# Super tokens in column groups, one image's gate logits a slot later, and low halves of the hidden layer in two pieces

## The chip, the cores and the metric

One core of one Trainium2 chip runs one launch. The metric is device time in microseconds (us); the execution with a profile and the runs without one are of the same kernel.

## What is computed

The input is four images of 96 channels and 56 x 56 pixels. Each goes through two residual steps.

The first is super-token attention. The image is cut into 7 x 7 cells of 8 x 8 pixels. The layer norm over channels of each pixel is compared with the nine cell means around its cell, and a softmax over the nine gives its affinities. The pixels, weighted by their affinities and divided by the sums of those, make 49 super tokens. Attention with 8 heads runs over these, and each pixel gets back the nine super tokens around it, weighted by its affinities.

```python
aff = softmax(einsum('bnpc,bnck->bnpk', pix, sf9) * scale)          # nine cells around each pixel
sft = fold3(einsum('bnpc,bnpk->bnck', pix, aff)) / (fold3(aff.sum(2)) + 1e-12)
x = x + unfold_and_weight(attention(sft), aff)
h = gelu(einsum('bsd,edh->ebsh', layernorm(x), w1) + b1)             # 4 experts, 96 -> 384
x = x + einsum('bse,ebsd->bsd', top2_gates, einsum('ebsh,ehd->ebsd', h, w2) + b2)
```

The second is a mixture of four experts with two chosen by a gate, here computed for all four and weighted by gates that are zero for two of them.

## The kernel before, in words

A tile is 128 pixels, two cells; an image has 25 tiles (T), the last one half full, in 7 units of four tiles. The experts' part runs in slots: 25 an image (six units by four experts, and a last slot that does all four experts for the half tile), 100 in all. Each engine has its program for the slots written out by hand, and semaphores tie them.

In slot i TensorE does, in this order (L1537 to L1550): a side visit if the table has one (half 0), `first_layer(i + 2)` (L1445), `second_bias(i)` (L1431, its product is L1443), a side visit (half 1), `second_layer(i)` (L1470). The bias of slot i waits until VectorE has added slot i - 1 to the tokens, since all slots sum in one PSUM bank. The second layer is done in half precision in three parts: the high half of the hidden values times the high and the low half of the weights (L1490, 24 products), then the low half of the hidden values times the high half of the weights (L1495, 12 products). A few slots (`whole`, L122) use 32-bit products instead (L1482).

ScalarE makes the hidden values with Gelu (`hidden_full`, L794) and casts them to 16 bits (`hidden_high`, L802), two slots ahead. VectorE subtracts to get the low half (`low_part`, L1115, the operation is L1123), one slot ahead, into one of two buffers, and adds the expert, weighted by its gate, to the tokens (`add_expert`, L1126, four operations of L1139). In most slots the low half for the next slot comes ahead of the addition; in the slots that `adds_first` (L72) names, it comes after it. VectorE also normalises units of tokens for later slots (L1034), ahead of the addition in slots 3, 4, 8 and 10.

While the slots of image b run, the first step of image b + 1 is done in side visits. Their order is a table of slots and halves (`EARLY`, L328): the super tokens ("SFT") in four parts in slots 3, 4, 4 and 5, turned back ("SUPT") in slot 5, queries, scores, heads, projection and from slot 11 on the pixels ("PIX"). Each visit has a PSUM bank, all of those in the slots the bank SIDE, and a reader on ScalarE or VectorE that must be done before the next visit to the bank. Cell sums ("SF", L1279), logits ("LOG") of image b + 2 come in slots 18 to 22. Image 0's first step stands ahead of the slots, in an order of its own (`first`, L313) with a few idle products between to fill waits (`FILL`).

The super tokens are in `sum_super` (L1310, the product is L1318): for each of 25 tiles the affinities, spread over 81 columns (`super_weight`, the nine by nine cells with a border), are the stationary matrix, and the tile's 102 columns (96 channels, 4 gate logits, deviation and mean) move. All 25 add up in one bank. `scale_affinities` (L272) writes the spread affinities on VectorE; `super_normalised` (L947) reads the sums. The cell sums use the array in four column groups of 32, tile t in group t % 4 (L1278 to L1280).

GpSimd takes the low halves of the normalised tokens (`tokens_low`, L563), weighs affinities (L547, L552), and computes deviations for the next image (`deviation`, L577, `pixel_deviation`, L592). The gate's logits of the next image (`gate_logits`, L1041) wait on VectorE for the latter, in slot 22; its ranks follow in slot 23, its exponential on ScalarE at the end of slot 23 (L862), sums and weights in slot 24. DMAs of the sync engine's queue load tokens and channels (L464 to L483) in the order of the program.

Of the kernel before, what the change touches and what calls it, by code (L numbers as in the profile page):

```python
# [10 lines left out]
ALU = mybir.AluOpType  # L11
# [49 lines left out]

NORMAL = {3: 3, 4: 4, 8: 5, 10: 6}
# [5 lines left out]
RING = 5  # L68
ALL = B * SLOTS
# [61 lines left out]

def constants():
# [14 lines left out]
    near = np.tile(np.concatenate([near, np.zeros((G, E))], axis=1), (1, G))  # L147
    spread = np.zeros((128, NP))
    for n in range(N):
# [3 lines left out]
            spread.astype(np.float32))  # L153


def build(nc, x, xtok, table, inner, cells, near, spread, wqkv, wproj, bproj, projx, gate_w, gate_b, w1, b1, w2, b2, out):

    with ExitStack() as ctx:
# [49 lines left out]
        affr = sb("affr", [PT, PAIRS * (TR * NP + 2 * GP)])  # L208
# [47 lines left out]
        def super_weight(t):  # L256
            return affr[:, t * NP:(t + 1) * NP]
# [14 lines left out]
        def scale_affinities(engine, k0, k1):  # L272

            wide = affr[:].rearrange("p (k q) -> p k q", k=PAIRS)[:, :, 0:TR * NP].rearrange("p k (j n) -> p k j n", j=TR)
# [3 lines left out]
            for p0, p1, last, j0, j1, at in ((0, PT, k1, 0, 3, 0), (0, PT, lower, 4, TR, GP), (0, CELL, k1, 3, 4, 0),  # L278
                                             (CELL, PT, lower, 3, 4, GP)):
                ins = engine.tensor_tensor(wide[p0:p1, k0:last, j0:j1, at:at + K9], narrow[p0:p1, k0:last, j0:j1, :],  # L280
                                           scale[p0:p1, k0:last, j0:j1].unsqueeze(3).to_broadcast(
                                               [p1 - p0, last - k0, j1 - j0, K9]), ALU.mult)
# [10 lines left out]
            tab_in spread_in small_in gatew_in weights_in w1_in near_in cells_in xa_in0 xa_in1 xa_in2 xa_in3  # L293
# [14 lines left out]
        READER = {"SF": "act", "CEN": "act", "LOG": "dve", "SFT": "dve", "AFT": "act", "SUPT": "act", "QKV": "dve",  # L308
# [5 lines left out]
                 + [(0, "SFT", 0), (0, "SUPT", 0), (0, "AFT", 0), (0, "QKV", 0), (0, "AFT", 1), (0, "SCO", 0),  # L314
# [13 lines left out]
        EARLY = {(3, 1): (1, "SFT", 0, 0, 4), (4, 0): (1, "SFT", 0, 1, 4), (4, 1): (1, "SFT", 0, 2, 4),  # L328
                 (5, 0): (1, "SFT", 0, 3, 4), (5, 1): (1, "SUPT", 0), (6, 0): (1, "QKV", 0), (6, 1): (1, "SCO", 0),
# [26 lines left out]
        def read_at(b, slot, half):  # L356
# [5 lines left out]
                (0, "SFT", 0): 5, (0, "AFT", 0): 1, (0, "AFT", 1): 1, (0, "PRT", 0): 5, (0, "HET", 0): 1, (0, "PRO", 1): 6, (0, "PIX", 3): 2, (1, "SF", 0): 3,  # L362
# [99 lines left out]
        def _(sp):  # L462
# [9 lines left out]
            sp.dma_start(spread_sb[:], spread).then_inc(S["spread_in"], 16)  # L472
            load_tokens(1)
# [9 lines left out]
            sp.wait_ge(S["w_hi"], 4)  # L483
# [152 lines left out]
        def _(act):  # L636
# [147 lines left out]
            def hidden_full(i):  # L784
# [7 lines left out]
                else:  # L792
                    act.wait_ge(S["hl_ready"], halved(i - 3))
# [16 lines left out]
            scale_weights()  # L810
# [12 lines left out]
            act.activation(scrap[:, 5:6], scrap[:, 0:1], ACT.Gelu)  # L823
            cells_summed(1)
# [40 lines left out]
        def _(dve):  # L865
# [220 lines left out]
            def split_first_weights():  # L1086
                dve.wait_ge(S["w_hi"], 4)
# [509 lines left out]
```

## Time and profile before

| | us |
|---|---|
| runs | 465.20, 463.86, 465.17 (median 465.17) |
| profiled execution | 465.72 |
| its span, first to last instruction | 463.9 |
| TensorE, VectorE, ScalarE, GpSimd busy in it | 451.5, 406.2, 339.4, 159.2 |

Busy time of an engine is the union of its instructions' durations. Matmuls are pipelined and their ends are modelled, so TensorE can be shown busy where it waits briefly. The granted TensorE clock is 0.999 of full speed over the span.

### The profile page before, as it was taken

To read this page: it belongs to the slowest core of one execution; us is meant where nothing else is said; L and a number is where in the kernel's file an instruction comes from. 1 tells how busy PE (TensorE), PEld (TensorE's weight loads), DVE (VectorE), ACT (ScalarE), POOL (GpSimd) and SP (SyncE) were. 2 spreads that over 40 slices of the span, in tenths; PEclk is the share of its full clock that TensorE was granted. 3 is DMA by queue.
4 is the path that set the end of the run, shared out by engine and by line. 5 is a ranking of instruction groups with operands and counts; after the bars stand their busy time and mean duration, and the time that the engine had idled before them with its cause. 6 is when DMAs were issued, how large, how long until landed. Compare 5 with 4: busy or idle time off the path is not lost.

```text
span 463.9 us, 14033 instructions
## 1 busy us (share of the span) xinstructions
PE 451.5 (97%) x5742; PEld 317.3 (68%) x5742; DVE 406.2 (88%) x1095; ACT 339.4 (73%) x315; POOL 159.2 (34%) x300
## 2 busy tenths in 40 slices
PE   9889999999999999999999999999999999999996
PEld 5666757766668876777667876776666666666665
DVE  7687888889999989978998889978999888998886
ACT  1046248787977678687977868778978787999983
POOL 4082147530541873131450832130460840112100
PEclk9999999999999999999999999999999999999999
DMA  8739108071300246052200241044200222342100
GB/s 239 237 130 281 33 16 165 19 132 28 61 19 3 52 54 142 18 100 60 61 19 3 54 53 37 18 75 84 45 22 15 55 53 37 44 61 52 28 18 21
DMA packets 65468, 30.67 MB, mean 66 GB/s; under 512 B 63374, under 2 KB 63510, under 8 KB 65013
## 3 DMA queue, kind: packets, MB, share of 16 engines
q1 hardware_dynamic: 64290, 27.49, 28.3%
q10 hardware_dynamic: 1114, 2.29, 1.6%
q8 instruction: 45, 0.74, 0.6%
q14 instruction: 19, 0.16, 0.1%
HBM read 12.37 MB, written 4.82 MB: 37 GB/s over the span
## 4 chain that ended last, share of the span: by engine, by line
PE 68%; DVE 17%; issue 4%; ACT 4%; DMA 3%; POOL 3%; SPq 1%; DVEq 0%; POOLq 0%; ACTq 0%
PE ps L1460 21%; PE ps L1490 17%; PE ps L1495 8%; PE ps L1466 5%; PE ps L1482 4%; DMA xt<-xtok 3%; DVE xt L1139 3%; PE ps L1318 3%; DVE hl L1123 3%; ACT h L794 2%; PE ps L1303 2%; PE ps L1398 2%; PE ps L1443 1%; DVE xs L1034 1%; ACT hh L802 1%
## 5 line engine op out<-in xcount | busy, mean ns | idle before, releaser
L794 ACT ACTIVATE h<-ps 128x1536 f32<-128x1536 f32 (+1 forms) x100 | 142.3, 1424 | 58.3 <-PE ps L1466 57.9
L1123 DVE TENSOR_TENSOR hl<-h,hh 128x1536 f16<-128x1536 f32 (+1 forms) x91 | 161.7, 1781 | 7.1 <-issue 6.9
L802 ACT CAST hh<-h 128x1536 f16<-128x1536 f32 (+1 forms) x91 | 133.3, 1465 | 2.9
L1139 DVE SCALAR_TENSOR_TENSOR xt<-ps,gl,xt 128x96 f32<-128x96 f32 (+1 forms) x400 | 99.7, 310 | 21.3 <-PE ps L1495 16.2
L567 POOL TENSOR_TENSOR x<-xs,x 128x384 f16<-128x384 f32 (+1 forms) x28 | 35.7, 1275 | 213.0 <-ACT x L759 213.0
L1490 PE MATMUL ps<-w_hi,hh 128*128 128x96 f16 x1092 | 104.5, 207 | 0.0
L1490 PE MATMUL ps<-w_lo,hh 128*128 128x96 f16 x1092 | 103.8, 206 | 0.0
L1490 PEld LDWEIGHTS ps<-w_hi,hh 128*128 128x128 f16 x1092 | 92.7, 98 | 10.9 <-issue 7.2
L1490 PEld LDWEIGHTS ps<-w_lo,hh 128*128 128x128 f16 x1092 | 94.1, 98 | 0.0
L1460 PE MATMUL ps<-xhl,w_b 128*128 128x512 f16 (+1 forms) x336 | 84.4, 353 | 0.0
L1460 PE MATMUL ps<-xhl,w_a 128*128 128x512 f16 (+1 forms) x336 | 84.2, 353 | 0.0
L1495 PE MATMUL ps<-w_hi,hl 128*128 128x96 f16 x1092 | 61.5, 206 | 0.4
L1460 PEld LDWEIGHTS ps<-xhl,w_b 128*128 128x128 f16 x336 | 32.4, 102 | 32.1
L1495 PEld LDWEIGHTS ps<-w_hi,hl 128*128 128x128 f16 x1092 | 50.9, 98 | 2.9 <-DVE hl L1123 2.6
L1466 PE MATMUL ps<-xhl,w_c 32*128 32x512 f16 (+1 forms) x336 | 40.8, 358 | 0.0
L1466 PEld LDWEIGHTS ps<-xhl,w_c 32*128 32x128 f16 x336 | 10.9, 90 | 39.2 <-issue 38.2
L1460 PEld LDWEIGHTS ps<-xhl,w_a 128*128 128x128 f16 x336 | 27.2, 102 | 13.3 <-issue 1.2
L1443 PE MATMUL ps<-b_hl,ones 32*128 32x384 f16 x100 | 33.1, 331 | 2.2 <-DVE xt L1139 1.8
L1303 PEld LDWEIGHTS ps<-sfw,xch 103*128 103x128 f32 (+1 forms) x224 | 27.9, 179 | 4.2 <-issue 2.5
L1303 PE MATMUL ps<-sfw,xch 103*128 103x124 f32 (+3 forms) x224 | 29.8, 264 | 0.0
L1482 PE MATMUL ps<-w_f,h 128*128 128x96 f32 x216 | 26.3, 278 | 0.0
L1502 PE MATMUL ps<-ones 128*128 128x384 f16 x121 | 25.1, 350 | 1.0 <-POOL ones L540 1.0
(172 smaller groups left out, 524.8 us busy)
## 6 DMA issues: line engine op xcount, KB each, us to landing
xch<-x SPq DMA_DIRECT2D x4, 1176.0 KB, 9.7
out<-xt SPq DMA_DIRECT2D x24, 192.0 KB, 2.5
xt<-xtok SPq DMA_DIRECT2D x4, 663.0 KB, 9.7
xt<-xtok SPq DMA_DIRECT2D x4, 612.0 KB, 8.0
h<-w ACTq DMA_DIRECT2D x2, 570.0 KB
h<-w ACTq DMA_DIRECT2D x1, 576.0 KB
xhl<-x SPq DMA_TRANSPOSE x28, 3.7
wqkv_sb<-wqkv ACTq DMA_DIRECT2D x1, 228.0 KB
```

The costliest lines, as they stand in the source:

```text
L567: pool.tensor_tensor(x16[:, rows, :, C:128], xs[:, rows, :].rearrange("p t (k c) -> p t k c", k=3), x16[:, rows, 0, 0:C].rearrange("p t (k ...
L794: act.activation(h32[:, i % 3, :, 0:width(i)], z, ACT.Gelu, scale=1.0 / WS).then_inc(S["h_ready"], 1)
L802: act.copy(hh[:, i % 3, :, 0:width(i)], h32[:, i % 3, :, 0:width(i)]).then_inc(S["hh_ready"], 1)
L1123: dve.tensor_tensor(hl[:, i % 2, :, 0:n], h32[:, i % 3, :, 0:n], hh[:, i % 3, :, 0:n], ALU.subtract).then_inc(S["hl_ready"], 1)
L1139: ins = dve.scalar_tensor_tensor(out=xt[0:n, b, t, 0:C], in0=ps[0:n, sum_bank(i), j * C:(j + 1) * C], scalar=gl[0:n, b % 2, t, e:e + 1], i ...
L1303: ins = pe.matmul(place(v)[p0:p1, at:at + copies * NLOG].rearrange("p (r n) -> p r n", n=NLOG), xch[:, t * PT + p0:t * PT + p1], sfw[:, r, ...
L1443: pe.matmul(y, ones16[0:ZONE, :], bias, start=True, stop=False, skip_group_check=True)
L1460: pe.matmul(ps[:, CH * (i % 2) + c, k * m:(k + 1) * m], ww[:, w0:w0 + 128], xhl[:, at, 0:last, part, 0:min(m, PT)], start=(part == 0), sto ...
L1466: ins = pe.matmul(ps[:, CH * (i % 2) + c, k * m:(k + 1) * m], w1_c[rows, e + k, :], xhl[rows, at, 0:last, 2, 0:min(m, PT)], start=False, s ...
L1482: ins = pe.matmul(y[:, j, :], h32[:, i % 3, c, n:n + PT], w2_f[:, e * CH + c, :], start=False, stop=(j == TU - 1 and c == CH - 1), skip_gr ...
L1490: pe.matmul(y[:, j, :], hh[:, i % 3, c, n:n + PT], ww[:, e * CH + c, :], start=False, stop=False, skip_group_check=True)
L1495: ins = pe.matmul(y[:, j, :], hl[:, i % 2, c, n:n + PT], w2_hi[:, e * CH + c, :], start=False, stop=(j == TU - 1 and c == CH - 1), skip_gr ...
```

## The change

Three edits and their consequences, cut to the core.

1. Super tokens: the affinities of the seven grid rows of cells are kept 32 columns wide (27 used). Grid row r gives four products (its tiles) that add up in the 32 PSUM partitions of column group r % 4. The visit SFT is now two: rows 0 to 3 (16 products) and rows 4 to 6 (12 products). VectorE copies each result to SBUF (`super_partial`), and a new visit FLD adds the rows up in the 81 cells with two products by a constant matrix `fold`, which a new DMA loads. `super_normalised` reads FLD's bank. In the slots SFT stands in slots 3 and 4, FLD at the head of slot 5. Image 0's order gets the same, and around it ScalarE's scaling of the second layer's weights (`scale_weights`) moves behind a later table load, VectorE's split of those weights behind `super_normalised`, and image 2's statistics are cut into 8 and 17 instead of 6, 6 and 13.
2. `gate_logits` of image 3 moves from slot 22 to slot 23.
3. `low_part` makes two pieces, of 1024 and 512 columns, each with its own count of the semaphore; `second_layer` waits for each.

```diff
+LOW_CHUNKS = ((0, 2), (2, 3))
-        affr = sb("affr", [PT, PAIRS * (TR * NP + 2 * GP)])
+        affr = sb("affr", [PT, PAIRS * ROW_PARTS * 2, ZONE])
+        parts_sb = sb("parts_sb", [128, 2, XC])
+        fold_sb = sb("fold_sb", [128, 2, NP])
...
-        EARLY = {(3, 1): (1, "SFT", 0, 0, 4), (4, 0): (1, "SFT", 0, 1, 4), (4, 1): (1, "SFT", 0, 2, 4),
-                 (5, 0): (1, "SFT", 0, 3, 4), (5, 1): (1, "SUPT", 0), ...
+        EARLY = {(3, 1): (1, "SFT", 0), (4, 1): (1, "SFT", 1), (5, 0): (1, "FLD", 0), (5, 1): (1, "SUPT", 0), ...
...
             sp.dma_start(spread_sb[:], spread).then_inc(S["spread_in"], 16)
+            sp.dma_start(fold_sb[:].rearrange("p f n -> p (f n)"), fold).then_inc(S["fold_in"], 16)
             load_tokens(1)
...
             affinities_high(0)
-            scale_weights()
             super_turned(0)
...
             act.activation(scrap[:, 5:6], scrap[:, 0:1], ACT.Gelu)
+            scale_weights()
             cells_summed(1)
...
+            def super_partial(b, k):
+                bank = opened((b, "SFT", k))
+                rows = ZONE * len(super_rows(k))
+                dve.tensor_copy(parts_sb[0:rows, k, :], bank[0:rows, 0:XC]).then_inc(S["side_dve"], 1)
...
-                dve.tensor_tensor(hl[:, i % 2, :, 0:n], h32[:, i % 3, :, 0:n], hh[:, i % 3, :, 0:n], ALU.subtract
-                                  ).then_inc(S["hl_ready"], 1)
+                for c0, c1 in LOW_CHUNKS:
+                    dve.tensor_tensor(hl[:, i % 2, c0:c1, 0:n], h32[:, i % 3, c0:c1, 0:n], hh[:, i % 3, c0:c1, 0:n],
+                                      ALU.subtract).then_inc(S["hl_ready"], 1)
...
             affinities_scaled_first(1)
+            super_partial(0, 0)
             first_weights(1)
-            split_weights()
+            split_second_bias()
+            super_partial(0, 1)
             super_normalised(0)
+            split_second_weights()
             dve.wait_ge(S["pool_set"], 4)
-            statistics(2, 0, 6)
             queries(0)
-            statistics(2, 6, 12)
+            statistics(2, 0, 8)
             shift_scores(0)
-            statistics(2, 12, T)
+            statistics(2, 8, T)
...
-                    if slot == 22:
+                    if slot == (22 if b + 2 < B else 23):
                         gate_logits(b + 1)
...
+            def sum_super(b, k):
+                o = bank((b, "SFT", k))
+                pe.wait_ge(S["affr_ready"], 2 * b + k + 1)
+                for j in range(ROW_PARTS):
+                    for r in super_rows(k):
+                        g = r % 4 * ZONE
+                        ins = pe.matmul(o[g:g + ZONE, 0:XC], affr[:, r * ROW_PARTS + j, :], xt[:, b, super_tile(r, j), :],
+                                        start=(j == 0), stop=(j == ROW_PARTS - 1), skip_group_check=True)
+                ins.then_inc(S["side_done"], 1)
+
+            def fold_super(b):
+                pe.wait_ge(S["side_dve"], reads_up_to((b, "SFT", 1)))
+                if b == 0:
+                    pe.wait_ge(S["fold_in"], 16)
+                o = bank((b, "FLD", 0))
+                for k in range(2):
+                    rows = ZONE * len(super_rows(k))
+                    ins = pe.matmul(o[0:NP, 0:XC], fold_sb[0:rows, k, :], parts_sb[0:rows, k, :], start=(k == 0),
+                                    stop=(k == 1))
+                ins.then_inc(S["side_done"], 1)
...
-                pe.wait_ge(S["hl_ready"], halved(i))
-                for j, (n, e) in enumerate(parts):
-                    for c in range(CH):
-                        ins = pe.matmul(y[:, j, :], hl[:, i % 2, c, n:n + PT], w2_hi[:, e * CH + c, :],
-                                        start=False, stop=(j == TU - 1 and c == CH - 1), skip_group_check=True)
+                for m, (c0, c1) in enumerate(LOW_CHUNKS):
+                    pe.wait_ge(S["hl_ready"], low_pieces(i) - len(LOW_CHUNKS) + m + 1)
+                    for j, (n, e) in enumerate(parts):
+                        for c in range(c0, c1):
+                            ins = pe.matmul(y[:, j, :], hl[:, i % 2, c, n:n + PT], w2_hi[:, e * CH + c, :],
+                                            start=False, stop=(j == TU - 1 and c == CH - 1), skip_group_check=True)
```

## Rows read from the trace of the kernel before

**Rows 1.** The page: busy time of engines; GB/s in 40 slices.

```profile
PE 451.5 (97%) x5742; PEld 317.3 (68%) x5742; DVE 406.2 (88%) x1095; ACT 339.4 (73%) x315; POOL 159.2 (34%) x300
...
GB/s 239 237 130 281 33 16 165 19 132 28 61 19 3 52 54 142 18 100 60 61 19 3 54 53 37 18 75 84 45 22 15 55 53 37 44 61 52 28 18 21
```

**Rows 2.** Busy time by stretch (PE, PEld, DVE, ACT, POOL), then PEclk, DMA, GB/s.

```profile
79.32:84.76 5.44, 5.44 (x75) 4.32 (x74) 5.24 (x11) 4.36 (x4) 5.27 (x5) 1.00 0.00 0
84.76:90.64 5.88, 5.88 (x77) 4.53 (x76) 4.91 (x14) 4.97 (x5) 1.67 (x3) 1.00 0.14 38
184.98:190.85 5.87, 5.79 (x73) 4.42 (x71) 5.87 (x11) 2.96 (x3) 0.67 (x1) 1.00 0.01 3
123.40:138.70 15.30, 15.24 (x206) 9.92 (x205) 15.16 (x41) 12.13 (x9) 8.56 (x20) 1.00 0.14 35
391.10:417.30 26.20, 26.20 (x369) 17.26 (x368) 23.81 (x52) 24.59 (x19) 4.29 (x4) 1.00 0.35 47
```

**Rows 3.** Timeline of PE (start, length): bias products of slots 3 to 5.

```profile
79.32 0.33 PE L1443 MATMUL ps<-b_hl,ones 32*128 32x384 f16 x1
...
84.76 0.33 PE L1443 MATMUL ps<-b_hl,ones 32*128 32x384 f16 x1
...
90.64 0.33 PE L1443 MATMUL ps<-b_hl,ones 32*128 32x384 f16 x1
```

**Rows 4.** Chain that ended last (start, length): super-token products, cell sums.

```profile
30.80 2.32 PE ps L1318 x22
...
79.65 1.26 PE ps L1318 x12
...
141.22 1.34 PE ps L1279 x50
```

**Rows 5.** Timeline of DVE, start of image 0: a PSUM copy, statistics.

```profile
37.02 0.25 DVE L961 COPY kk<-ps 128x98 f32<-128x98 f32 x1
...
37.35 0.88 DVE L884 BATCH_NORM_STATS2 st<-xt 128x6 f32<-128x96 f32 x5
```

**Rows 6.** Timeline of DVE, slot 3 of image 0.

```profile
80.97 1.76 DVE L1123 TENSOR_TENSOR hl<-h,hh 128x1536 f16<-128x1536 f32 x1 [0.20 <-issue]
82.65 1.04 DVE L1034 TENSOR_SCALAR xs<-xt,rstd,mr 128x95 f32<-128x95 f32 x4
83.60 0.99 DVE L1139 SCALAR_TENSOR_TENSOR xt<-ps,gl,xt 128x96 f32<-128x96 f32 x4
```

**Rows 7.** All instructions of the low half's line, min/median/max ns.

```profile
L1123 DVE TENSOR_TENSOR hl<-h,hh x91: 949/1751/2497, 79.0 to 457.5; 128x1536 f16<-128x1536 f32 x90, 128x768 f16<-128x768 f32 x1
```

**Rows 8.** Chain that ended last: low products in slots 12 and 17.

```profile
121.64 0.51 PE ps L1495 x12
...
140.53 0.68 PE ps L1495 x12
```

**Rows 9.** Timeline of DVE, slots 17 and 18 of image 2: additions.

```profile
360.02 0.99 DVE L1139 SCALAR_TENSOR_TENSOR xt<-ps,gl,xt 128x96 f32<-128x96 f32 x4 [0.78 <-PE ps L1495]
...
363.46 0.77 DVE L1139 SCALAR_TENSOR_TENSOR xt<-ps,gl,xt 128x96 f32<-128x96 f32 x3 [0.78 <-PE ps L1495]
```

**Rows 10.** Timelines of POOL and DVE: two GpSimd operations, VectorE beside them.

```profile
31.26 1.84 POOL L268 TENSOR_TENSOR cellw<-rstd,tab 128x48 f32<-128x48 f32 x1
...
31.63 1.34 DVE L1095 SCALAR_TENSOR_TENSOR w_lo<-h,w_hi 128x1152 f16<-128x1152 f32 x1
...
218.72 2.18 POOL L567 TENSOR_TENSOR x<-xs,x 128x384 f16<-128x384 f32 x1 [13.44 <-ACT x L759]
...
220.04 0.92 DVE L1034 TENSOR_SCALAR xs<-xt,rstd,mr 128x95 f32<-128x95 f32 x1
```

**Rows 11.** Timelines of DVE and PE, slots 22 to 24 of image 2.

```profile
373.54 0.96 DVE L1046 TENSOR_TENSOR gl<-xt,rstd 128x100 f32<-128x100 f32 x1 [0.47 <-POOL mr L604]
...
375.47 0.99 DVE L1139 SCALAR_TENSOR_TENSOR xt<-ps,gl,xt 128x96 f32<-128x96 f32 x4
...
376.51 0.33 PE L1443 MATMUL ps<-b_hl,ones 32*128 32x384 f16 x1 [1.08 <-DVE xt L1139]
```

More of the change, by code:

```diff
@@ L129, in halved, with low_pieces @@
     return sum(not whole(k) for k in range(i + 1))
+def low_pieces(i):
+    return len(LOW_CHUNKS) * halved(i)
 def constants():
@@ L147, in constants @@
     near = np.tile(np.concatenate([near, np.zeros((G, E))], axis=1), (1, G))
+    fold = np.zeros((128, 2, NP))
+    for r in range(G):
+        for k in range(K9):
+            fold[r % 4 * ZONE + k, r // 4, (r + k // GP) * GP + k % GP] = 1.0
     spread = np.zeros((128, NP))
@@ L152, in constants, with build @@
     return (table.astype(np.float32), row.astype(np.float32), cells.astype(np.float32), near.astype(np.float32),
-            spread.astype(np.float32))
-def build(nc, x, xtok, table, inner, cells, near, spread, wqkv, wproj, bproj, projx, gate_w, gate_b, w1, b1, w2, b2, out):
+            spread.astype(np.float32), fold.reshape(128, 2 * NP).astype(np.float32))
+def build(nc, x, xtok, table, inner, cells, near, spread, fold, wqkv, wproj, bproj, projx, gate_w, gate_b, w1, b1, w2, b2, out):
     with ExitStack() as ctx:
@@ L254, in build, with super_rows, super_tile @@
         hl = sb("hl", [128, 2, CH, UT], F16)
-        def super_weight(t):
-            return affr[:, t * NP:(t + 1) * NP]
+        def super_rows(k):
+            return range(4 * k, min(G, 4 * k + 4))
+        def super_tile(r, j):
+            return r * TR // 2 + j
         def cell_weight(t):
@@ L1308, in logits @@
                     ins.then_inc(S["side_done"], 1)
-            def sum_super(b, part, parts):
-                v = (b, "SFT", 0)
-                if part == 0:
-                    bank(v)
-                for t in share(T, part, parts):
-                    if t in HALF_T:
-                        pe.wait_ge(S["affr_ready"], 2 * b + HALF_T.index(t) + 1)
-                    n = tokens_of(t)
-                    ins = pe.matmul(place(v)[0:NP, 0:XC], super_weight(t)[0:n, :], xt[0:n, b, t, :], start=(t == 0),
-                                    stop=(t == T - 1), skip_group_check=True)
-                if part == parts - 1:
-                    ins.then_inc(S["side_done"], 1)
+            def sum_super(b, k):
[17 more added lines that the diff above has]
+                ins.then_inc(S["side_done"], 1)
             def turn_affinities(b, k):
@@ L1410, in side @@
                 elif kind == "SFT":
-                    sum_super(b, part, parts)
+                    sum_super(b, k)
+                elif kind == "FLD":
+                    fold_super(b)
                 elif kind == "AFT":
@@ L1559, in lay @@
         return np.ascontiguousarray(np.asarray(a))
-    table, inner, cells, near, spread = constants()
+    table, inner, cells, near, spread, fold = constants()
     wqkv = np.asarray(L0_conv_qkv_w).reshape(HEADS, 3, HD, C).transpose(3, 1, 0, 2)
@@ L1578 @@
         "spread": spread,
+        "fold": fold,
         "wqkv": lay(wqkv),
```

45 lines of the change are left out of this document (25 added, 20 removed).

## The prediction, made before the changed kernel was seen

> **What bounds the kernel now.** The page first: TensorE is busy 97% of the span and VectorE 88% [rows 1], so a gain on the one needs room on the other. The second view is busy time by stretch [rows 2], because the share is an average over stages with different limits. In the block of image 3 TensorE is busy for all of 26.20 us, about eight slots, and VectorE for 23.81: TensorE sets the pace there, some 3.27 us a slot. In slots 13 to 16 of image 0 VectorE is busy 15.16 of 15.30 us: there VectorE sets it, 3.82 a slot. Between lie the slots that the super tokens of the next image lengthen. The bias products of slots 3, 4 and 5 of image 0 [rows 3] start 5.44 and 5.88 us apart, 2.2 and 2.6 more than a plain slot. TensorE is busy in all of both; VectorE is busy 5.24 of 5.44 in the first and 4.91 of 5.88 in the second, and in image 1 it is busy 5.87 of 5.87 in the first [rows 2]. That decides this change: the first of the two slots has no room on VectorE, the second has about 1 us.
>
> **The change, part by part.** The profiled execution took 465.72 us, 0.55 above the median 465.17 of the runs. Durations are from that execution; the sum is a difference to it and is carried over to the median. 0.3% is 1.4 us, about what a measurement of this kernel can tell from no change.
>
> *Super tokens, TensorE.* An image has 25 products, two records each. Twelve records took 1.26 us: 0.21 a product, 5.2 an image [rows 4]. The cell sums run the same 25 tiles in four column groups of 32: 50 records in 1.34 us, 0.054 a product or 0.214 for a round of four [rows 4]. After the change there are 16 products in four groups (four rounds, 0.86), 12 in three groups (four rounds again, 0.86) and a fold of two products at the old width (0.42): 2.14, so TensorE is relieved of 3.0 us an image. The first part stands whole in slot 3, the second in slot 4, the fold ahead of slot 5.
>
> *Super tokens, VectorE.* Two new copies out of PSUM an image, of 102 columns; the nearest row is one of 98 columns, 0.25 us [rows 5], some 0.22 behind another instruction. The copy of slot 3 stands in VectorE's queue ahead of the normalising of a unit (1.04) and of the addition of the expert (0.99), for which the next slot's bias waits.
>
> So I walk slots 3 and 4 of image 0. VectorE begins the low half for slot 4 at 80.97, when the cast it needs is there, and ends the addition of slot 3 at 84.59 [rows 6]. With 0.07 for a second piece (below) and 0.22 for the copy it ends at 84.9. The bias started at 84.76 and now starts at 84.9: **slot 3 gains nothing**, although TensorE needs only 5.44 - 12 x 0.21 + 0.86 = 3.8 us of it. Slot 4 needs 5.88 - 13 x 0.21 + 0.86 + 0.42 = 4.4 on TensorE. VectorE has low half, copy, normalising and addition in it, 1.74 + 0.22 + 0.95 + 0.9 = 3.8, which fits. I take 4.5, which after the 0.15 lost leaves 1.2. In images 1 and 2 VectorE has no idle time in slot 3 [rows 2] and two or three low halves ahead of the addition, so some 0.5 is lost before slot 4 gives 1.3: 0.8 each. Sum: **-2.8 us**. Bounds: +1.3 (six copies paid, nothing gained) to -9.0 (3 x 3.0).
>
> *Low halves in two pieces.* One of 1536 columns takes 1751 ns, the one of 768 takes 949 [rows 7]: 1.04 ns a column and about 0.15 fixed, of which some 0.08 overlaps the neighbour. A second piece thus costs 0.07 us. It happens 91 times, 6.4 us of VectorE in all, but counts only where VectorE sets the pace: slots 12 to 16 of images 0 to 2, 15 in all (15 x 0.07 = 1.05), two low halves ahead of the addition of slot 8 (6 x 0.07 = 0.4), the image starts and image 0's late statistics (0.35). In the other direction, TensorE can begin the low products some 0.5 us sooner and has four of twelve left when the last piece lands, 0.17 instead of 0.51. Where it waits for the low half at the end of a stretch that VectorE sets, 0.68 for the usual 0.51 [rows 8], and is the bound from there on, 0.3 is won, in images 0 and 1: -0.6. In slots 17 to 22 of image 2 the addition comes first, and the loop of addition, low half and low products closes in 3.44 us, with VectorE idle 0.78 for the products [rows 9]. With 0.34 less and 0.07 more it closes in 3.17, under TensorE's 3.27: up to 0.19 a slot over six slots, less what normalising takes in two of them: **-0.8**. Bounds of the whole edit: +6.4 to -2.5.
>
> GpSimd matters here. A GpSimd subtraction that began during a low half took 2.18 us, to 220.90, and VectorE's next instruction, the normalising of one tile, took 0.92 [rows 10], where four tiles take 1.04 [rows 6]: the two exclude each other, and the one that waited got in between. But another, begun at 31.26, sat through a VectorE product that began 0.37 after it, and ended at 33.10 [rows 10]. The rows disagree on whether GpSimd gets in between two back-to-back pieces. I count half, +0.4, for the short operations in slots 12 to 16. The Trainium skill, "SBUF — State Buffer", section "SBUF: two separate sides", calls the ports that the two share an exclusive lock, held for the whole instruction by whichever starts first; by that, a boundary between pieces is a place where it can change hands, and rival 3 is what that would cost.
>
> *Gate logits of image 3.* They wait for GpSimd's deviations until 373.54 and hold VectorE to 375.47, ahead of the addition of slot 23, so that the bias of slot 24 starts at 376.51 after 1.08 idle [rows 11]. One slot later, that addition runs as soon as its products are there, some 1.8 us sooner. But the logits then stand ahead of the addition of slot 24, and the ScalarE exponential that needs them, with its table loads, comes later. I take half of the stall: **-0.9** (bounds -1.8, all of it, to +0.5, if the late exponential delays the next cast).
>
> *Start.* The second half of image 0's super tokens was 2.32 us on the path [rows 4] and becomes 0.86, a copy of 0.25 and a fold of 0.42: -0.8 at best. The split of the second layer's weights leaves the path too. But eight statistics instead of six stand ahead of the shift of the scores, 0.35 more (five take 0.88 [rows 5]), and the fold's table, 128 x 162 x 4 bytes = 83 KB, goes ahead of image 1's tokens, whose landing VectorE waits for: 0.35 at 237 GB/s [rows 1]. I take **+0.2** (-0.5 to +0.7). ScalarE's scaling of weights moves behind a table load into idle time, the smaller zeroing lies under the first loads, and the later weight DMAs keep their triggers: nothing; if that cover were gone, the scaling is one pass over as many columns as the split beside it, some 1.3 us [rows 10].
>
> **Sum:** -2.8 + (1.05 + 0.4 + 0.35 - 0.6 + 0.4 =) 1.6 - 0.8 - 0.9 + 0.2 = -2.7 us: 463.0 for the profiled execution, **462.5** for the median.
>
> **Rivals.** (1) *Much faster*: slot 3 gains as well and all 9.0 us of TensorE come through instead of 2.8: 456.3. For it: TensorE is busy in both slots. Against it: VectorE's 5.24 of 5.44 and 5.87 of 5.87 [rows 2]. (2) *No net change*: images 1 and 2 lose in slot 3 what slot 4 gives (-1.2 in place of -2.8), and the loop of image 2 stays bound by normalising (0 instead of -0.8): -0.3, 464.9. For it: VectorE's full slot 3. (3) *Slower, by GpSimd*: where a subtraction is pending at a boundary it takes the ports and the second piece waits 0.78 [rows 10], at two places in each of three images, 4.7, and 0.4 more for the short ones: 467.6. It decides where VectorE has less than that idle in the slot. (4) *Slower, by VectorE*: its idle time between slots is waiting, not room, so that all 68 split low halves of images 0 to 2 (4.8) and all six copies (1.3) count, and the super tokens give nothing: +6.1 - 0.9 - 0.8 + 0.2 = +4.6, 469.8. It decides from where a slot's idle time is under 0.3. Against it: 1 us idle in slot 4 [rows 2].
>
> **How the numbers follow.** Chances: forecast 0.52, rival 1 0.09, rival 2 0.22, rival 3 0.09, rival 4 0.08. The forecast's own range, in which the super tokens give 1.6 to 4.0 and the other terms together move by about 1, is 460 to 464.6. Rival 1 and the forecast's edge are left out below, rival 4 and half of rival 3 above: 459.3 to 466.4. Faster by over 0.3%, under 463.8: most of the forecast (0.44) and rival 1, 0.53. Slower, over 466.6: rivals 3 and 4, 0.16. The same: 0.31.
>
> **What would show it.** Right: 28 super products in about 1.7 us; slot 3 of images 0 to 2 no shorter, its bias waiting for VectorE's addition; slot 4 near 4.5; the two pieces of a low half 1.82 us from first start to last end; slots 13 to 16 near 3.89; slots 18 to 22 of image 2 near 3.27; the bias of slot 24 there no longer idle. Wrong: slot 3 at 3.8 (rival 1); second pieces of over 0.7 us beside GpSimd (rival 3); slots 5 to 11 longer than before (rival 4).

## The result, and the profile after

The changed kernel took 468.06 us, the median of six executions (467.0 to 468.86), beside 464.93 for the kernel before on the same chip (463.86 to 465.59). The ratio is 1.0068, 95% interval 1.0051 to 1.0085: slower by 0.7%, where 462.5 us had been forecast. The profiled execution took 468.86 us with a span of 466.9, 3.0 us more than the span of before. Four of the six executions, this one among them, had a mean granted clock of 0.996 and took 468.02 to 468.86; the other two had 0.998 and 0.999 and took 467.00 and 467.76.

The page after, its rows of busy time and the shares of the chain that ended last:

```profile
PE 445.5 (95%) x5791; PEld 308.7 (66%) x5791; DVE 419.1 (90%) x1194; ACT 339.5 (73%) x315; POOL 153.6 (33%) x300
...
PE 48%; DVE 35%; ACT 6%; issue 5%; DMA 3%; SPq 1%; DVEq 0%; ACTq 0%
```

Beside [rows 1] TensorE has 6.0 us less to do, as meant, and VectorE 12.9 us more: eight copies, 91 second pieces, and time in which VectorE stood inside an operation. The chain went to VectorE, 35% of it; before it was 17%.

Where the 3.0 us arose is read from the starts of the bias products, one a slot, in both traces. Up to the first bias: +0.6. Image 0: slot 3 +1.20, slot 4 +0.15, all others together +0.5. Image 1: +0.7 (slot 4 -1.15; slots 3 and 5 +0.80; the rest +1.1). Image 2: -1.6 (slot 4 -1.41, slots 17 to 22 -0.80, slots 23 and 24 -1.28; against them +1.9). Image 3: +1.5, of it 0.45 in slot 0 and 0.34 to 0.35 in each of slots 5, 8 and 11.

The first place is slots 3 and 4 of image 0. Busy time by stretch of the kernel after, columns as in [rows 2]: the two slots, a stretch of image 1 around the start of its slot 4, four single microseconds of slots 3 and 4, slots 13 to 16 of image 0 and slots 17 to 22 of image 2:

```profile
79.92:86.56 6.64, 4.48 (x83) 2.91 (x82) 6.50 (x14) 6.46 (x6) 4.74 (x5) 1.00 0.01 2
86.56:92.59 6.03, 6.03 (x75) 4.80 (x75) 5.48 (x16) 2.89 (x4) 1.38 (x2) 0.72 0.41 89
189.00:195.00 6.00, 4.25 (x71) 2.73 (x68) 6.00 (x15) 4.34 (x4) 0.00 (x0) 1.00 0.04 11
...
85.00:86.00 1.00, 0.00 (x0) 0.00 (x0) 1.00 (x6) 0.97 (x2) 0.00 (x0) 1.00 0.00 0
...
87.00:88.00 1.00, 1.00 (x29) 0.84 (x24) 1.00 (x2) 1.00 (x2) 0.00 (x0) 0.86 0.49 138
88.00:89.00 1.00, 1.00 (x16) 1.00 (x15) 1.00 (x3) 1.00 (x3) 0.72 (x1) 0.50 0.22 59
...
91.00:92.00 1.00, 1.00 (x7) 0.57 (x6) 0.97 (x7) 0.00 (x0) 0.00 (x0) 0.94 1.07 207
...
125.78:141.29 15.51, 15.28 (x205) 9.81 (x203) 15.37 (x45) 11.94 (x10) 8.30 (x19) 1.00 0.13 33
354.31:374.45 20.14, 20.14 (x304) 13.83 (x305) 18.70 (x47) 16.64 (x13) 11.05 (x22) 1.00 0.16 32
```

TensorE stands still for 2.16 us of slot 3, while VectorE is busy 6.50 of 6.64. In slot 4 TensorE is busy throughout, but the granted clock is down to 0.50 (1.2 of 2.4 GHz) between 88 and 91 us. The next to last row is a forecast met, 15.51 / 4 = 3.88 us a slot. In the last, TensorE is busy for all of 20.14 us and the six slots gave the 0.8 that was forecast, but at 3.36 a slot, where slots 18 to 22 had been put near 3.27.

The timelines of the kernel after, VectorE, GpSimd and TensorE (start, length, engine, line, operation): slots 3 and 4 of image 0, then slot 5 of image 3:

```profile
79.63 3.79 DVE L1154 TENSOR_TENSOR hl<-h,hh 128x1024 f16<-128x1024 f32 x4
83.33 0.26 DVE L970 COPY parts_sb<-ps 128x102 f32<-128x102 f32 x1
83.50 2.10 DVE L1059 TENSOR_SCALAR xs<-xt,rstd,mr 128x95 f32<-128x95 f32 x4
85.52 0.98 DVE L1170 SCALAR_TENSOR_TENSOR xt<-ps,gl,xt 128x96 f32<-128x96 f32 x4
...
88.33 1.93 DVE L1059 TENSOR_SCALAR xs<-xt,rstd,mr 128x95 f32<-128x95 f32 x4
...
83.50 1.32 POOL L567 TENSOR_TENSOR affn<-aff,affs 128x675 f32<-128x675 f32 x1
88.28 0.98 POOL L587 TENSOR_TENSOR x<-xs,x 128x384 f16<-128x384 f32 x1 [3.45 <-ACT x L779]
...
86.56 0.33 PE L1486 MATMUL ps<-b_hl,ones 32*128 32x384 f16 x1 [2.16 <-DVE xt L1170]
86.82 0.90 PE L1349 MATMUL ps<-xt,affr 128*32 128x102 f32 x24
...
401.02 2.55 DVE L1154 TENSOR_TENSOR hl<-h,hh 128x1024 f16<-128x1024 f32 x2
403.50 0.98 DVE L1170 SCALAR_TENSOR_TENSOR xt<-ps,gl,xt 128x96 f32<-128x96 f32 x4
...
401.82 1.21 POOL L587 TENSOR_TENSOR x<-xs,x 128x384 f16<-128x384 f32 x1 [14.68 <-ACT x L779]
```

What to see: in slot 3 GpSimd's affinity weights begin at 83.50, with VectorE's normalising, and the four tiles take 2.10 where they took 1.04 [rows 6]. Such a meeting of the two engines, in which one stands inside its operation until the other is done, is called a collision below. The addition for which the bias waits stands behind the four tiles. In slot 4 the same happens again (1.93). In image 3 a GpSimd subtraction becomes ready during the first piece of a low half. The pair of pieces then takes 2.55 us from first start to last end, where 1.81 is usual; the second piece, seen alone, took 1.41 instead of 0.68. The super products cost what was forecast: 12 in 0.90 us.

### The profile page after: what moved, and what is told of

The parts are those of the page before. It is cut to its first block, busy times and chain, and to the rows that moved or that the text cites. A ratio compares the mean times of both kernels' runs of the same rounds, so it can differ in the third digit from the quotient of the medians.

```text
span 466.9 us, 14239 instructions
## 1 busy us (share of the span) xinstructions
PE 445.5 (95%) x5791; PEld 308.7 (66%) x5791; DVE 419.1 (90%) x1194; ACT 339.5 (73%) x315; POOL 153.6 (33%) x300
## 4 chain that ended last, share of the span: by engine, by line
PE 48%; DVE 35%; ACT 6%; issue 5%; DMA 3%; SPq 1%; DVEq 0%; ACTq 0%
PE ps L1533 15%; PE ps L1503 14%; DVE hl L1154 11%; DVE xt L1170 8%; PE ps L1539 7%; ACT h L814 4%; DMA xt<-xtok 3%; PE ps L1509 3%; DVE st L1033 3%; DVE xs L1059 2%; DVE xt L1024 2%; PE ps L1336 2%; ACT hh L822 2%; PE ps L1525 1%; PE ps L1486 1%
## 5 line engine op out<-in xcount | busy, mean ns | idle before, releaser
L1154 DVE TENSOR_TENSOR hl<-h,hh 128x512 f16<-128x512 f32 (+1 forms) x182 | 172.2, 989 | 5.3 <-issue 4.2
L587 POOL TENSOR_TENSOR x<-xs,x 128x384 f16<-128x384 f32 (+1 forms) x28 | 32.9, 1174 | 216.7 <-ACT x L779 216.7
L1539 PEld LDWEIGHTS ps<-w_hi,hl 128*128 128x128 f16 x1092 | 52.0, 98 | 0.2
L1503 PEld LDWEIGHTS ps<-xhl,w_a 128*128 128x128 f16 x336 | 27.4, 102 | 12.9 <-issue 1.2
L1059 DVE TENSOR_SCALAR xs<-xt,rstd,mr 128x95 f32<-128x95 f32 x92 | 28.0, 362 | 0.0
L1546 PE MATMUL ps<-ones 128*128 128x384 f16 x130 | 27.0, 349 | 1.0 <-POOL ones L560 1.0
```

The source lines that it names most:

```text
L587: pool.tensor_tensor(x16[:, rows, :, C:128], xs[:, rows, :].rearrange("p t (k c) -> p t k c", k=3), x16[:, rows, 0, 0:C].rearrange("p t (k ...
L1059: ins = dve.tensor_scalar(xs[:, t, 0:C - 1], xt[:, b, t, 0:C - 1], rstd2[:, t:t + 1], mr[:, t:t + 1], ALU.mult, ALU.add)
L1154: dve.tensor_tensor(hl[:, i % 2, c0:c1, 0:n], h32[:, i % 3, c0:c1, 0:n], hh[:, i % 3, c0:c1, 0:n], ALU.subtract).then_inc(S["hl_ready"], 1)
L1503: pe.matmul(ps[:, CH * (i % 2) + c, k * m:(k + 1) * m], ww[:, w0:w0 + 128], xhl[:, at, 0:last, part, 0:min(m, PT)], start=(part == 0), sto ...
L1539: ins = pe.matmul(y[:, j, :], hl[:, i % 2, c, n:n + PT], w2_hi[:, e * CH + c, :], start=False, stop=(j == TU - 1 and c == CH - 1), skip_gr ...
```

## The experiments

Each kernel is compared with the kernel before on the same chip; kernels measured together share its runs. The medians of the kernel before were 464.93, 465.41, 465.70 and 465.36 us in the four sets of runs, so it is the ratios that can be compared down the table. They stand with 95% intervals:

| kernel | median us | ratio to before |
|---|---|---|
| the change | 468.06 | 1.0068 (1.0051 to 1.0085) |
| gate logits alone | 464.16 | 0.9972 (0.9956 to 0.9988) |
| two pieces alone | 470.99 | 1.0116 (1.0091 to 1.0141) |
| super tokens alone | 464.70 | 0.9985 (0.9969 to 1.0002) |
| change, normalising behind the addition | 465.86 | 1.0004 (0.9994 to 1.0014) |
| change, GpSimd later in slots 3 and 4 | 464.97 | 0.9987 (0.9974 to 1.0000) |
| change, idle products (one slot early) | 467.94 | 1.0053 (1.0035 to 1.0071) |
| change, GpSimd not between pieces | 467.06 | 1.0034 (1.0020 to 1.0047) |
| change, pieces only late | 462.20 | 0.9924 (0.9907 to 0.9941) |
| change, idle products in the standstill | 467.55 | 1.0044 (1.0027 to 1.0060) |
| pieces only late, GpSimd later | 460.11 | 0.9878 (0.9859 to 0.9897) |
| pieces only late, units normalised later | 462.73 | 0.9945 (0.9926 to 0.9965) |
| pieces only late, super tokens of before | 463.49 | 0.9956 (0.9940 to 0.9973) |

**Each part alone.** First the gate logits, on the kernel before:

```diff
-                    if slot == 22:
+                    if slot == (22 if b + 2 < B else 23):
                         gate_logits(b + 1)
```

> The kernel before with one edit: image 3's gate logits in slot 23 instead of 22. Theory A (the parts add up as the slot intervals of the two traces read): slot 23 shorter by 1.65, slots 24 and 0 of image 3 longer together by some 0.8, net -0.8 to -0.9, so 464.1 us beside 464.9. Rival B (what slot 23 gives is given back whole by the ranks and the sums behind it): within 0.3 of the kernel before.

Measured: -0.28%, 1.3 us. Slot 23 is 1.47 shorter, and the next four slots give 0.25 back, less than theory A had. So theory A holds, with a little more than its number.

The two pieces alone, on the kernel before (in VectorE's program; TensorE's two waits as in the change):

```diff
-                dve.tensor_tensor(hl[:, i % 2, :, 0:n], h32[:, i % 3, :, 0:n], hh[:, i % 3, :, 0:n], ALU.subtract
-                                  ).then_inc(S["hl_ready"], 1)
+                for c0, c1 in LOW_CHUNKS:
+                    dve.tensor_tensor(hl[:, i % 2, c0:c1, 0:n], h32[:, i % 3, c0:c1, 0:n], hh[:, i % 3, c0:c1, 0:n],
+                                      ALU.subtract).then_inc(S["hl_ready"], 1)
```

> The kernel before with one edit: the low halves in two pieces (two hidden chunks, then one), TensorE waits for each. Theory A (GpSimd starts an operation between the two pieces, and VectorE's second piece waits for it): +0.34 in each of slots 0, 5, 8 and 11 of image 3, +0.1 to +0.25 in slots 8 to 12 and +0.07 in slots 12 to 16 of images 0 to 2, -0.8 in slots 17 to 22 of image 2; sum about +3, so 468 us. The prediction's own terms (no cost in image 3): +1.6 - 0.8 = +0.8, so 465.7 us. If the prediction's terms hold here, the loss of the whole change has to come from the super tokens.

Measured: +1.16%, 5.4 us, more than either number and more than the whole change lost. (Its trace, with the clock at 0.999, has 4.6 of it.) The places of theory A are there (+0.34 in slots 5, 8 and 11 of image 3; +0.07 in slots 13 to 16; -0.8 in slots 17 to 22 of image 2), but for slot 0 of image 3, where GpSimd comes too early here (+0.07). The largest place that was in neither list is slot 3 of image 0, +0.97. Timelines of that kernel, both engines:

```profile
82.80 2.05 DVE L1041 TENSOR_SCALAR xs<-xt,rstd,mr 128x95 f32<-128x95 f32 x4
84.77 0.98 DVE L1147 SCALAR_TENSOR_TENSOR xt<-ps,gl,xt 128x96 f32<-128x96 f32 x4
...
82.97 1.33 POOL L554 TENSOR_TENSOR affn<-aff,affs 128x675 f32<-128x675 f32 x1
```

GpSimd's work ahead of this operation ends sooner here, because it too gets in between pieces, so that it now lands on the normalising. So the pieces alone bring about the collision of slot 3.

The super tokens alone: the change, with these two lines taken back.

```diff
-LOW_CHUNKS = ((0, 2), (2, 3))
+LOW_CHUNKS = ((0, 3),)
...
-                    if slot == (22 if b + 2 < B else 23):
+                    if slot == 22:
```

> The changed kernel with whole low halves and image 3's gate logits back in slot 22, so that the super tokens in column groups stand alone. Theory A: the start +0.3 to +0.6, slot 3 of image 0 +1.2 and its slot 4 no gain (TensorE idle over 2 us, the granted clock then at half), slots 3 to 5 of images 1 and 2 together -0.4 to -0.7 each; sum +0.3 to +1.3, so 465.2 to 466.2 us. The prediction's own terms: -2.8 + 0.2, so 462.3 us.

Measured: -0.15%, 0.7 us; the interval just includes no change. Slots 3 to 5: image 0 +1.2, image 1 -0.75, image 2 -1.24. The three parts add up to -0.28 + 1.16 - 0.15 = +0.73%, near the +0.68% of the change, but in part by chance, as slot 3 of image 0 is lost only once: +0.97 with the pieces alone, +1.07 with the super tokens alone, +1.20 with both. Here GpSimd comes about as long after the low half as in the kernel before, but the copy has moved the normalising, so that the last of the four tiles would begin when GpSimd has just begun:

```profile
84.27 2.05 DVE L1059 TENSOR_SCALAR xs<-xt,rstd,mr 128x95 f32<-128x95 f32 x4
...
84.92 1.34 POOL L567 TENSOR_TENSOR affn<-aff,affs 128x675 f32<-128x675 f32 x1
```

This kernel also shows a whole low half beside the GpSimd operation that gets in between pieces. Timelines of both engines, slot 5 of image 3:

```profile
399.73 1.76 DVE L1154 TENSOR_TENSOR hl<-h,hh 128x1536 f16<-128x1536 f32 x1 [0.16 <-issue]
401.63 0.99 DVE L1170 SCALAR_TENSOR_TENSOR xt<-ps,gl,xt 128x96 f32<-128x96 f32 x4
...
400.51 1.74 POOL L587 TENSOR_TENSOR x<-xs,x 128x384 f16<-128x384 f32 x1 [17.41 <-ACT x L779]
```

The subtraction keeps its 1.76 us; it is GpSimd that stretches, to 1.74. One long operation shuts GpSimd out; a cut in it can let GpSimd in. It need not. In the change an operation of GpSimd's began during the first piece and ended behind it at 37 of the 91 cuts. At 12 of these the second piece was held up: six took 1.40 to 1.41 us (in slot 10 of images 1 and 2 and in slots 0, 5, 8 and 11 of image 3) and six 0.85 to 0.88. At 11 a GpSimd operation ended during the second piece and cost it under 0.1. At 14 it ended only behind the second piece, which took its usual time, so GpSimd had been kept out of both. The subtraction that got in between in image 3 is among these, in slot 5 of image 0:

```profile
96.81 1.81 DVE L1154 TENSOR_TENSOR hl<-h,hh 128x1024 f16<-128x1024 f32 x2
...
97.14 2.25 POOL L587 TENSOR_TENSOR x<-xs,x 128x384 f16<-128x384 f32 x1 [7.42 <-ACT x L779]
```

No run shows what decides whether it gets in.

**Slots 3 and 4.** Two ways of taking the collision apart, from the VectorE side and from the GpSimd side. The change, with normalising behind the addition:

```diff
-                if b + 1 < B and own_unit(b, slot) is not None:
+                if b + 1 < B and own_unit(b, slot) is not None and slot not in (3, 4):
                     normalise(b, own_unit(b, slot))
...
-                if b + 1 == B and own_unit(b, slot) is not None:
+                if (b + 1 == B or slot in (3, 4)) and own_unit(b, slot) is not None:
                     normalise(b, own_unit(b, slot))
```

> The changed kernel with the normalising of slots 3 and 4 of images 0 to 2 put behind the addition of its slot instead of ahead of it; nothing else. Theory A (VectorE stands in normalising while GpSimd has the ports, and the addition, for which TensorE's bias waits, stands behind it): slot 3 of image 0 back by 1 us, its slot 4 by 1.4 with no half clock, slot 5 of images 1 and 2 by 0.4 each; 468.1 - 3 = 465 us. Rival C (VectorE's sum of work in slots 3 and 4 is what counts, so an order within the slot only moves the wait): 467.5 to 468.5 us, the wait in slot 4 or 5 instead of 3.

Measured: 465.86, 0.64% below the change's ratio. Slot 3 of image 0 -2.0, slot 4 -1.1, but slot 5 +1.3: part of the wait moved on, as rival C has it, yet 1.85 of 3.14 us stayed won.

The change, with GpSimd made to wait and VectorE's order untouched:

```diff
             def affinity_weights(b):
                 pool.wait_ge(S["affr_ready"], 2 * b + 2)
+                pool.wait_ge(S["xs_ready"], (b - 1) * G + own_unit(b - 1, 3) + 1)
...
+                    if b + 1 < B and slot == 4:
+                        pool.wait_ge(S["xs_ready"], b * G + own_unit(b, 4) + 1)
                     if own_unit(b, slot - 1) is not None:
                         tokens_low(b, own_unit(b, slot - 1))
```

> The changed kernel with VectorE's order untouched; only GpSimd waits: in slot 3 its affinity weights, in slot 4 the low parts of a unit's tokens, each until VectorE has normalised the unit of that slot, so that they run beside the additions as in the kernel before. Theory A (GpSimd holds VectorE's normalising up): slot 3 of image 0 6.64 -> 5.6, with less TensorE idle no half clock behind it and slot 4 6.03 -> 4.5 to 4.9, slot 5 of images 1 and 2 -0.4 each; sum -3, so 465 us. Rival C (VectorE simply has too much work in slots 3 to 5): the same slots within 0.2 of the changed kernel's, 468 us.

Measured: 464.97, 0.81% below the change's ratio. Slot 3 of image 0 5.58, slot 4 4.42 at clock 1.00; slot 5 of images 1 and 2 did not get shorter (5.1), and that of image 0 became as long. Timelines of both engines in this kernel:

```profile
82.80 1.04 DVE L1062 TENSOR_SCALAR xs<-xt,rstd,mr 128x95 f32<-128x95 f32 x4
83.75 0.99 DVE L1173 SCALAR_TENSOR_TENSOR xt<-ps,gl,xt 128x96 f32<-128x96 f32 x4
...
84.06 1.33 POOL L568 TENSOR_TENSOR affn<-aff,affs 128x675 f32<-128x675 f32 x1 [1.22 <-issue]
```

Normalising is back at 1.04, and the same GpSimd operation costs the additions beside it nothing (0.99). Its end falls on the low half behind them, whose two pieces take 2.42 us instead of 1.81, where slot 4 has room for it. VectorE's list of work is unchanged, so rival C falls.

**The clock.** What did the half clock of slot 4 cost by itself? The change, with idle products for TensorE; at first they stood at the wrong place, ahead of the bias that begins slot 3.

```diff
                         first_layer(i + 2)
+                if i == 3:
+                    pe.wait_ge(S["h_ready"], i + 2)
+                    keep_busy(6)
                 second_bias(i)
```

> The changed kernel with six idle products (128 x 384, nobody reads them) on TensorE in slot 3 of image 0, where it stands still for 2.2 us ahead of the bias; nothing else. Theory A (the granted clock fell to half because TensorE stood still there, and slot 4 paid for it): slot 3 unchanged at 6.6, clock 1.0 throughout, slot 4 6.03 -> 4.5 to 5.0; 467 us. Rival D (slot 4 is held up by VectorE's normalising beside GpSimd, 1.93 instead of 1.04, and the clock costs nothing on top): slot 4 stays at 5.7 or above, 468 us.

Inconclusive: the wait put slot 2 up by 1.39 and slot 3 down by 1.40, so that TensorE stood still less in slot 3. The clock stayed at 1.00 and slot 4 took 4.42 in the profiled execution, the fastest of eight (465.63 to 469.49); the median is that of the change within the intervals. Again, at the right place:

```diff
                         first_layer(i + 2)
+                if i == 4:
+                    pe.wait_ge(S["side_dve"], reads_up_to((1, "SFT", 0)))
+                    for _ in range(6):
+                        pe.matmul(ps[:, SIDE, 0:TU * C], ones16[:], ones16[:, 0:C].unsqueeze(1).to_broadcast([128, TU, C]),
+                                  start=True, stop=True)
                 second_bias(i)
```

> The changed kernel with six idle products (128 x 384, nobody reads them) on TensorE in the stretch in which it stands still for 2.2 us, ahead of the bias that ends slot 3 of image 0 (in the run before they stood one slot too early). Theory A (the granted clock fell to half because TensorE stood still there): slot 3 stays at 6.6, clock 1.0 throughout, slot 4 6.03 -> 4.5 to 5.3 (VectorE's normalising beside GpSimd is still there). Rival D (VectorE sets slot 4 anyway): clock 1.0 and slot 4 at 5.8 or above.

Measured: slot 3 6.64 as in the change, slot 4 4.66, slot 5 +0.49; 467.55 us. Timeline of TensorE and busy time by stretch in this kernel:

```profile
83.60 1.15 PE L1594 MATMUL ps<-ones 128*128 128x384 f16 x6
85.84 0.33 PE L1486 MATMUL ps<-b_hl,ones 32*128 32x384 f16 x1 [1.09 <-DVE xt L1170]
```

```profile
85.00:86.00 1.00, 0.16 (x1) 0.09 (x1) 1.00 (x5) 0.97 (x2) 0.00 (x0) 1.00 0.00 0
86.00:87.00 1.00, 1.00 (x27) 0.75 (x27) 1.00 (x2) 1.00 (x2) 0.00 (x0) 1.00 0.20 56
87.00:88.00 1.00, 1.00 (x26) 1.00 (x26) 1.00 (x3) 1.00 (x3) 0.45 (x1) 1.00 0.51 141
88.00:89.00 1.00, 1.00 (x21) 0.96 (x18) 1.00 (x3) 0.72 (x2) 0.93 (x2) 1.00 0.02 8
```

With a standstill of 1.09 us in place of 2.16 the clock holds, and slot 4 is 1.37 shorter though VectorE normalises beside GpSimd as before. 0.49 of it is lost again in slot 5, so by the traces the half clock costs 0.9 us: a second-order price of the collision. The ratios do not separate this kernel from the change, as their intervals overlap; the executions of the change at a clock of 0.996 and those above it lie about as far apart (0.8 between their medians).

**Between the pieces.** The change, with GpSimd held in image 3 until both pieces are made:

```diff
             def tokens_low(b, r):
+                if b + 1 == B and r >= 2:
+                    pool.wait_ge(S["hl_ready"], (136, 146, 152, 158, 164)[r - 2])
                 pool.wait_ge(S["xs_ready"], b * G + r + 1)
```

> The changed kernel with GpSimd made to wait in image 3 until both pieces of the low half have been made before it takes the low parts of a unit's tokens (five of them). Theory A (GpSimd's operation starts when the first piece ends, and the second piece waits for it): the second piece back from 1.41 to 0.69 us, slots 0, 5, 8 and 11 of image 3 shorter by 0.35 each; 466.6 us. Rival E (two pieces are dearer in image 3 by themselves, by the second operation and the second wait): slots 5, 8 and 11 stay at 3.54, 468 us.

Measured: 467.06, 0.34% or 1.6 us below the change's ratio, near the number, and slots 5, 8 and 11 at 3.20. Timelines of both engines, slot 5 of image 3:

```profile
399.74 1.83 DVE L1156 TENSOR_TENSOR hl<-h,hh 128x1024 f16<-128x1024 f32 x2
401.72 0.99 DVE L1172 SCALAR_TENSOR_TENSOR xt<-ps,gl,xt 128x96 f32<-128x96 f32 x4 [0.15 <-PE ps L1541]
...
401.65 0.92 POOL L589 TENSOR_TENSOR x<-xs,x 128x384 f16<-128x384 f32 x1 [14.93 <-DVE hl L1156]
```

The pair takes 1.83, the piece costs nothing by itself in image 3, and rival E falls. In the trace image 3 is 1.2 us shorter: slots 0 and 1 together gave 0.35, like each of the others, and slots 6 and 7 took 0.1 back.

**Pieces only where they pay.** The change, pieces in slot 17 of images 0 and 1 and slots 17 to 22 of image 2:

```diff
-LOW_CHUNKS = ((0, 2), (2, 3))
...
+def low_chunks(i):
+
+    b, slot = divmod(i, SLOTS)
+    return ((0, 2), (2, 3)) if slot == 17 and b < 2 or b == 2 and 17 <= slot < 23 else ((0, 3),)
```

> The changed kernel with the low halves in two pieces only in slot 17 of images 0 and 1 and slots 17 to 22 of image 2, whole everywhere else. By the intervals of the run with the two pieces alone: those slots keep -0.2, -0.2 and -0.8; all other slots get back what the pieces cost there, some 0.8 in image 0, 1.4 in image 1, 1.3 in image 2 and 1.2 in image 3; so 468.1 - 4.5 = 463.5 us. Rival (a piece pays off only where the pieces around it are pieces too, or the GpSimd collisions of slots 3 to 5 simply fall otherwise): 465 or above.

Measured: 462.20, better than the number, and its rival falls. Slot 3 of image 0 is still 1.08 longer than before. This kernel with GpSimd's two waits of above as well:

```diff
+                pool.wait_ge(S["xs_ready"], (b - 1) * G + own_unit(b - 1, 3) + 1)
...
+                    if b + 1 < B and slot == 4:
+                        pool.wait_ge(S["xs_ready"], b * G + own_unit(b, 4) + 1)
```

> The changed kernel with both of the edits that gained: pieces only in the late slots, and GpSimd's two operations of slots 3 and 4 behind VectorE's normalising. If the two gains add (-5.9 and -3.1 against the changed kernel's 468.1, less some 0.8 that both counted in image 0's slots 3 and 4 and image 2's slot 5): 459 to 460 us, slot 3 of image 0 at 5.5, slot 4 at 4.4. If they are one and the same gain: 462.

Measured: **460.11 us, 1.2% below the kernel before**, the best of all. Timelines of TensorE, VectorE and GpSimd, and busy time by stretch (slots 3, 4 and 5 of image 0):

```profile
83.80 0.33 PE L1494 MATMUL ps<-b_hl,ones 32*128 32x384 f16 x1 [1.03 <-DVE xt L1178]
...
81.81 1.03 DVE L1067 TENSOR_SCALAR xs<-xt,rstd,mr 128x95 f32<-128x95 f32 x4
...
83.06 1.33 POOL L573 TENSOR_TENSOR affn<-aff,affs 128x675 f32<-128x675 f32 x1 [0.57 <-issue]
```

```profile
78.29:83.80 5.51, 4.48 (x82) 2.91 (x82) 5.30 (x12) 5.36 (x5) 4.78 (x5) 1.00 0.01 3
83.80:88.22 4.42, 4.42 (x73) 3.19 (x74) 4.38 (x13) 3.99 (x5) 1.54 (x3) 1.00 0.16 46
88.22:93.22 5.00, 4.70 (x61) 3.35 (x61) 4.47 (x12) 3.75 (x4) 0.47 (x2) 1.00 0.79 82
```

Slot 3 stays set by VectorE (TensorE stands still 1.03), slot 4 is TensorE's own, and slot 5 is 0.35 longer than before: TensorE waits there for the super tokens to be normalised. A further try, without GpSimd's waits and with units 3 and 4 normalised in slots 4 and 6:

```diff
-NORMAL = {3: 3, 4: 4, 8: 5, 10: 6}
-FIRST_NORMAL = {3: 3, 4: 4, 9: 5, 10: 6}
+NORMAL = {4: 3, 6: 4, 8: 5, 10: 6}
+FIRST_NORMAL = {4: 3, 6: 4, 9: 5, 10: 6}
```

> The kernel with pieces only in the late slots, GpSimd without its waits, and units 3 and 4 normalised in slots 4 and 6 instead of 3 and 4 in images 0 to 2. If slot 3 is set by VectorE's queue (two low halves, a copy, the normalising, the additions): slot 3 5.5 -> 4.6 in image 0 and 5.0 in images 1 and 2, slot 6 at most +0.3; 458 to 460 us. If GpSimd falls on the normalising again in its new place: some 0.5 to 1 per image given back, 461 to 463.

Measured: 462.73. Beside the kernel just shown, slot 3 is shorter by 0.3 to 0.95, but slot 6 is 1.07 longer in every image, its normalising 2.28 us beside a GpSimd operation of 1.43, and slot 8 0.7 to 0.8: the collision moved. Last, what the column groups are worth: the kernel before with the gate logits' edit and the late pieces.

```diff
+    return ((0, 2), (2, 3)) if slot == 17 and b < 2 or b == 2 and 17 <= slot < 23 else ((0, 3),)
...
-                    if slot == 22:
+                    if slot == (22 if b + 2 < B else 23):
```

> The kernel before with the gate logits' edit and with pieces only in the late slots; super tokens as before. By the runs so far: 465.5 - 1.2 (gate) - 1.2 (late pieces, slots 17 to 22) = 463 us. Beside the run with GpSimd later and late pieces this gives what the super tokens in column groups are worth where GpSimd is out of the way: if the prediction's term of -2.8 holds there, the two differ by 2.5 to 3.5; if the column groups gain nothing by themselves, by under 1.

Measured: 463.49, that is 0.78% of the time before, 3.6 us, above the kernel with column groups and GpSimd out of the way (3.4 between the medians). In slots 3 to 5 the two differ by 1.06, 1.31 and 1.27 us in images 0, 1 and 2, 3.6 together.

## Why the prediction was wrong, step by step

- *What bounds the kernel*: right. Slots 13 to 16 are VectorE's, late slots and image 3 TensorE's.
- *Super tokens, TensorE*: right. Products and fold took 0.91, 0.90 and 0.55 us, 2.36 beside 2.14 forecast.
- *Super tokens, VectorE* ("slot 3 gains nothing", "I take 4.5", sum -2.8): the walk is right for VectorE alone. Without the collision slot 3 takes 5.51 and slot 4 4.42, and the term is worth some 3.5 us, although slot 5, which the walk left out, is 0.34 to 0.45 longer. In the change it failed for image 0, -1.2 forecast and +1.35 measured in slots 3 and 4, because the walk moved VectorE's queue by 0.3 us against GpSimd's without looking at what GpSimd does at that moment. Before, its affinity weights ran beside the additions, left them at 0.99 and only lengthened the low half behind them (to 1.98); now they run beside normalising, +1.06, and through the standstill the clock costs 0.9 more. In slots 3 to 5 of images 1 and 2 the change gave 0.35 and 0.68, where 0.8 each had been forecast.
- *Low halves* (+1.6 and -0.8): **this is the step that failed by most.** The cost of a piece (0.07), slots 13 to 16, slot 8 and the -0.8 of image 2 came as forecast. The -0.6 of images 0 and 1 came as -0.44 in slot 17, of which slot 22 took 0.40 back. Wrong was that it "counts only where VectorE sets the pace". In image 3 TensorE does, with VectorE idle about 0.3 us a slot [rows 2]; a second piece that waits 0.73 for GpSimd uses that up and more. And "half, +0.4" was too little for GpSimd: alone, the two pieces cost 5.4 us instead of 0.8, about 1 us of it in the collision of slot 3, which the super tokens bring about as well. How much of the other places' loss in images 0 to 2 is GpSimd's was not taken apart; that the pieces make it is shown by the kernel with pieces only late.
- *Gate logits* (-0.9): the mechanism was right, the size -1.3.
- *Start* (+0.2): not to be told apart. Over the ten profiled executions with the new start the first bias came between 1.0 sooner and 1.5 later than before, on average within 0.1. One of these is the 0.6 above; the latest, with the super tokens alone, had a granted clock of 0.50 from 44 to 47 us.
- *The sum*: +0.2, -0.9 and -2.8 + 0.8 forecast; measured alone, gate logits -1.3, super tokens with the start -0.7, pieces +5.4.
- *Rivals*: rival 3, given 0.09, names the mechanism, and that its 467.6 is near the 468.06 measured is in part luck. It counted two places in each of three images, at 0.78 each, and did not say which. Six second pieces did wait some 0.73, but the four in image 3 cost 0.34 to 0.45 a slot, and slot 3 of image 0, with the clock behind it, was not in its sum. Its condition, VectorE with less idle time in the slot than the wait, is what decided in image 3. The list of signs had it too: second pieces of over 0.7 us beside GpSimd. Rival 1 is excluded by slot 3 (6.64). Rival 2 is excluded by the 0.8 of slots 17 to 22 of image 2, though images 1 and 2 gave less in slots 3 to 5 than forecast. Rival 4 is excluded by slots 6, 7 and 9 of images 0 to 2, which are as long as before within 0.02.

The rule of the Trainium skill, "SBUF — State Buffer", section "SBUF: two separate sides", of an exclusive lock held for the whole instruction by whichever starts first, is what these runs show: a whole low half is untouched while GpSimd stretches to 1.74, and a pair of pieces goes from 1.83 to 2.55. The GpSimd operation at 31.26, which sat through a VectorE product begun after it [rows 10], only seems to speak against it: VectorE was then already in an operation, from 31.16 to 31.70. It does show, like the 14 cuts above, that a boundary between two VectorE operations is not always handed over.

## What to carry to other kernels

Before an operation of VectorE is cut or moved, lay GpSimd's timeline beside it: a shift of a few tenths of a microsecond can cost a whole operation of GpSimd, so it is priced by what runs beside it and not by its length. Cut only where the consumer behind is the bound and GpSimd has nothing pending, since every cut is a place where GpSimd can get in and the rest then waits for what is left of its operation. Where the two meet, let GpSimd wait for a stretch in which VectorE reads PSUM.

## What the runs showed of the hardware

- The same GpSimd operation (128 x 675, 1.3 us) doubles VectorE's normalising from on-chip memory (1.04 to 2.10) and leaves its additions out of PSUM as they are (0.98 to 0.99), but lengthens the low half behind them (2.42 instead of 1.81). The same section of the Trainium skill limits the lock to certain VectorE operations, by their mode or by two inputs from on-chip memory, and the trace agrees as far as these two go.
- After TensorE had stood still for 2.16 us the granted clock was at half (1.2 GHz) from within 87 to 88 until within 91 to 92 us. After 1.09 us in the same place it stayed at 2.4 GHz, and so it did around a standstill of 1.75 us in image 1 (the row 189.00:195.00). One standstill cost 0.9 us besides its own length. Half clock does not come in every execution: with pieces only late it came in the profiled execution after 2.04 us (mean clock 0.996), while four of the six executions had a mean clock of 1.000.
